# Thirty-two groups of four, with the first factor made on GpSimd

### Which function is being tuned?

```python
# x: 2 x 2048 x 512; ctx: 2 x 77 x 512; Ws, W: 512 x 512; w: 512
z = layernorm(x)
txt_proj  = einsum('btd,de->bte', ctx, Ws)
feat_proj = einsum('bfd,de->bfe', z, W)
h   = tanh(txt_proj[:, None] + feat_proj[:, :, None] + b)     # 2 x 2048 x 77 x 512
rho = einsum('bftd,d->bft', h, w) + mask
att = softmax(rho)                                            # over the 77 text columns
txt_h = einsum('bft,btd->bfd', att, ctx)
x = x + tanh(g_xattn) * (tanh(txt_h @ Wcw) * z + tanh(txt_h @ Wcb))
# then a gated feed-forward with weights and activations rounded to integers
x = x + tanh(g_ffn) * ffn(layernorm(x))
```

### What was edited?

Phase 5 has five groups in place of four, so there are 32 groups and 128 columns of 616 go that way. The product of four factors is no longer made as a polynomial with four coefficients (three combined steps and an addition) but as (E + c1), then three combined steps (E + c) * d. The first factor comes from GpSimd, except for each phase's first group and the second group of all, where VectorE makes it with an addition. The coefficients' tables on GpSimd fall away. Batch 1's tiles are normalised every five pieces in place of six, three quarters of the projection for phase 4 move to earlier pieces, and with them its exponential. The plan's assumed durations are changed. The spread of the down projection's scales now waits for the last quantised weights.

```diff
--- before.py
+++ after.py
@@ -42,7 +42,7 @@
     SLOT, NSLOT = 3 * S, 3
     EARLY, FIRST = 9, 6
     PHASES = B * EC
-    GROUPS = (3, 4, 4, 4, 4, 4, 4, 4)
+    GROUPS = (3, 4, 4, 4, 4, 5, 4, 4)
     MASK_STEPS = 1 + PHASES + sum(len(set(GROUPS[ph:ph + EC])) for ph in range(0, PHASES, EC))
     LIMIT = 10.5
     NG = sum(GROUPS)
@@ -53,6 +53,8 @@
     POOLED = [g + 1 < NG and PHASE_OF[g] // EC == PHASE_OF[g + 1] // EC for g in range(NG)]
     POOLED_TO = [sum(POOLED[:g]) for g in range(NG + 1)]
     TAILS_TO = [g - POOLED_TO[g] for g in range(NG + 1)]
+    OPENER = [g == GROUP0[PHASE_OF[g]] or g == 1 for g in range(NG)]
+    OPENERS_TO = [sum(OPENER[:g]) for g in range(NG + 1)]
     KG = -(-T // 32)
     Q4 = 4
     assert S == Q4 * 512 and B == 2 and D == Q4 * P and T <= 32 * KG
@@ -121,8 +123,7 @@
         scol = aux[:, 7168:7680]
 
         E_HOME = [ring[:, 8 * S:9 * S], late[:, 0:S]] * 2 + [ring[:, 8 * S:9 * S], aux[:, 2048:4096]] * 2
-        coef = aux[:, 7040:7040 + PHASES * 4 * GMAX].rearrange("p (s m g) -> p s m g", s=PHASES, m=4)
-        wterm = aux[:, 7168:7168 + PHASES * 16 * GMAX].rearrange("p (s m g i) -> p s m g i", s=PHASES, m=4, g=GMAX)
+        wterm = aux[:, 7040:7040 + PHASES * 16 * GMAX].rearrange("p (s m g i) -> p s m g i", s=PHASES, m=4, g=GMAX)
 
         ident = sb("ident", [P, P])
         identb = sb("identb", [P, P], bf16)
@@ -240,6 +241,8 @@
         pooled_ready = sem("pooled_ready")
         first_done = sem("first_done")
         prod_ready = sem("prod_ready")
+        base_ready = sem("base_ready")
+        base_first = sem("base_first")
         tanh_done = sem("tanh_done")
         shifted = sem("shifted")
         exp_done = sem("exp_done")
@@ -308,14 +311,14 @@
         CROW_AT, MASK_AT = 27, 10
         STATS_AT = {84 + 4 * i: i for i in range(BT)}
         CHAIN_AT = {148 + 2 * k: k for k in range(2)}
-        NORM_AT = {172 + 6 * i: i for i in range(BT)}
+        NORM_AT = {172 + 5 * i: i for i in range(BT)}
         MAX1_AT = {at + 2: i for at, i in NORM_AT.items()}
         TRANS_AT = {at + BEHIND: i for at, i in NORM_AT.items()}
         COPY_AT = {later(at): i for at, i in TRANS_AT.items()}
 
         FEATS, FEAT_AT = [], {}
         for ph in range(B * EC):
-            turns = {3: (-17, -9, 16, 26), 4: (10, 22, 34, 52), 5: (20, 30, 40, 50)}.get(ph, (10, 20, 30, 40))
+            turns = {3: (-17, -9, 16, 26), 4: (7, 17, 26, 37), 5: (20, 30, 40, 50)}.get(ph, (10, 20, 30, 40))
             for part in range(Q4):
                 if ph:
                     for k in range(EC):
@@ -346,8 +349,8 @@
         EXP_P = {ph: p for p, ph in EXP_E_AT.items()}
 
         def make_plan():
-            step, exp_e, clamp = 1.9, 1.9, 1.25
-            poly, recip, prod, pooled = 7.06, 14.16, 2.25, 4.65
+            step, exp_e, clamp = 1.9, 1.9, 2.45
+            poly, recip, prod, pooled = 4.72, 15.22, 2.25, 4.65
             lag, clock, free, pool_free = 2.5, 0.0, 8.0, 0.0
             acts, terms, ops, ends, starts = [], [], [], [], []
             for ph in range(PHASES):
@@ -460,6 +463,11 @@
             e3 = e_sb[:, c, :].rearrange("p (r t) -> p r t", r=Q4)
             return prods[c % 2], e3, crow[:, :, 1, :]
 
+        def c_of(g, i):
+            ph = PHASE_OF[g]
+            t = 4 * (g - GROUP0[ph]) + i
+            return ctab[:, ph % EC, ph // EC, t:t + 1]
+
         @block.sync
         def _(sp):
             def x_pair(g):
@@ -613,18 +621,12 @@
                 ones = bcast[:, 0:n * GMAX].rearrange("p (e g) -> p e g", e=n)
                 c = ctab[:, e0:e1, bt, :].rearrange("p e (g q i) -> p e g q i", q=2, i=2)
                 w = wterm[:, ph0:ph0 + n, :, :, :].rearrange("p e m g (q i) -> p e m g q i", q=2)
-                sm, pr, co = cpair[:, 0, 0:n, :, :], cpair[:, 1, 0:n, :, :], coef[:, ph0:ph0 + n, :, :]
+                sm, pr = cpair[:, 0, 0:n, :, :], cpair[:, 1, 0:n, :, :]
                 for q in range(2):
                     tt(sm[:, :, :, q], c[:, :, :, q, 0], c[:, :, :, q, 1], ALU.add)
                     tt(pr[:, :, :, q], c[:, :, :, q, 0], c[:, :, :, q, 1], ALU.mult)
-                tt(co[:, :, 3, :], sm[:, :, :, 0], sm[:, :, :, 1], ALU.add)
-                tt(co[:, :, 0, :], pr[:, :, :, 0], pr[:, :, :, 1], ALU.mult)
-                tt(co[:, :, 2, :], sm[:, :, :, 0], sm[:, :, :, 1], ALU.mult)
-                tt(co[:, :, 2, :], co[:, :, 2, :], pr[:, :, :, 0], ALU.add)
-                tt(co[:, :, 2, :], co[:, :, 2, :], pr[:, :, :, 1], ALU.add)
                 tt(w[:, :, 0, :, 0, 0], pr[:, :, :, 0], sm[:, :, :, 1], ALU.mult)
                 tt(w[:, :, 0, :, 1, 0], pr[:, :, :, 1], sm[:, :, :, 0], ALU.mult)
-                tt(co[:, :, 1, :], w[:, :, 0, :, 0, 0], w[:, :, 0, :, 1, 0], ALU.add)
                 for q in range(2):
                     for i in range(2):
                         tt(w[:, :, 1, :, q, i], c[:, :, :, q, i], pr[:, :, :, 1 - q], ALU.mult)
@@ -634,7 +636,7 @@
                         tt(w[:, :, 3, :, q, i], c[:, :, :, q, i], ones, ALU.mult)
                 for q in range(2):
                     for i in range(2):
-                        tt(w[:, :, 0, :, q, i], co[:, :, 0, :], ones, ALU.mult)
+                        tt(w[:, :, 0, :, q, i], pr[:, :, :, 0], pr[:, :, :, 1], ALU.mult)
                 for e in range(e0, e1):
                     row = wterm[:, EC * bt + e, :, :, :]
                     nc.gpsimd.tensor_scalar(row, row, wneg[:, e:e + 1], None, ALU.mult).then_inc(coef_ready, 1)
@@ -653,10 +655,22 @@
                 e = E_HOME[ph]
                 pool.wait_ge(lead_ready, g + 1)
                 pool.wait_ge(scored, max(POS[g, 0], POS[g - 1, 3] if g else 0) + 1)
-                pool.wait_ge(poly_step, 4 * (g + 1) + 4)
+                pool.wait_ge(poly_step, 3 * (g + 2))
                 nc.gpsimd.tensor_tensor(term(g, 2), term(g, 1), e, ALU.mult).then_inc(pooled_ready, 1)
                 pool.wait_ge(pooled_ready, 2 * POOLED_TO[g] + 1)
                 nc.gpsimd.tensor_tensor(term(g, 3), term(g, 2), e, ALU.mult).then_inc(pooled_ready, 1)
+
+            def base(g):
+
+                ph = PHASE_OF[g]
+                pool.wait_ge(ctab_ready, 1 if ph == 0 else 2)
+                pool.wait_ge(e_ready, ph + 1)
+                pool.wait_ge(poly_step, 3 * g)
+                if g >= 2:
+                    pool.wait_ge(lead_ready, g - 1)
+                    tails_done(pool, g - 2)
+                    pool.wait_ge(scored, POS[g - 2, 2] + 1)
+                nc.gpsimd.tensor_scalar(poly[g % 2], E_HOME[ph], 1.0, c_of(g, 1), ALU.mult, ALU.add).then_inc(base_ready, 1)
 
             clamp_text(0)
             pool.wait_ge(consts_one, 2)
@@ -668,6 +682,8 @@
             for g in range(NG):
                 if POOLED[g]:
                     pooled_terms(g)
+                if g + 2 < NG and not OPENER[g + 2]:
+                    base(g + 2)
                 if g == 0:
                     tables(0, 1, EC)
                 if g == 1:
@@ -1003,28 +1019,30 @@
             def x_poly(g):
 
                 ph = PHASE_OF[g]
-                j = g - GROUP0[ph]
                 e, d = E_HOME[ph], poly[g % 2]
                 if g == GROUP0[ph]:
                     dve.wait_ge(e_raw, ph + 1)
                     v.tensor_scalar(e, e, math.exp(-2 * LIMIT), math.exp(2 * LIMIT), ALU.max, ALU.min).then_inc(e_ready, 1)
                 dve.wait_ge(e_ready, ph + 1)
-                dve.wait_ge(coef_ready, ph + 1)
-                if g >= 2:
-                    dve.wait_ge(scored, POS[g - 2, 2] + 1)
-                    tails_done(dve, g - 2)
-                co = [coef[:, ph, m, j:j + 1] for m in range(4)]
-                v.scalar_tensor_tensor(d, e, co[3], e, ALU.add, ALU.mult).then_inc(poly_step, 1)
-                for k in (2, 1):
-                    dve.wait_ge(poly_step, 4 * g + 3 - k)
-                    v.scalar_tensor_tensor(d, d, co[k], e, ALU.add, ALU.mult).then_inc(poly_step, 1)
+                dve.wait_ge(ctab_ready, 1 if ph == 0 else 2)
+                if OPENER[g]:
+                    if g >= 2:
+                        dve.wait_ge(scored, POS[g - 2, 2] + 1)
+                        tails_done(dve, g - 2)
+                    v.tensor_scalar(d, e, c_of(g, 1), None, ALU.add).then_inc(base_first, 1)
+                    dve.wait_ge(base_first, OPENERS_TO[g] + 1)
+                else:
+                    dve.wait_ge(base_ready, g + 1 - OPENERS_TO[g])
+                for n, i in enumerate((0, 2)):
+                    if n:
+                        dve.wait_ge(poly_step, 3 * g + n)
+                    v.scalar_tensor_tensor(d, e, c_of(g, i), d, ALU.add, ALU.mult).then_inc(poly_step, 1)
 
             def x_recip(g):
-                d, ph = poly[g % 2], PHASE_OF[g]
-                j = g - GROUP0[ph]
-                dve.wait_ge(poly_step, 4 * g + 3)
-                v.tensor_scalar(d, d, coef[:, ph, 0, j:j + 1], None, ALU.add).then_inc(poly_step, 1)
-                dve.wait_ge(poly_step, 4 * g + 4)
```

(5 more changed lines are left out.)

### What does the profiler show before the change?

One profiled execution on the slowest core, in us unless ns is written; L12 is line 12 of the kernel. 1 busy time (PEld: TensorE's weight loads), 2 busy tenths in 40 slices (PEclk: granted clock), 3 DMA queues, 4 the chain that ended last, 5 costly groups with the idle time before them and its releaser, 6 DMA issues.

```text
span 1243.0 us, 17281 instructions
## 1 busy us (share of the span) xinstructions
PE 1047.8 (84%) x7117; PEld 326.8 (26%) x7139; DVE 1132.5 (91%) x966; ACT 1118.7 (90%) x741; POOL 347.4 (28%) x245
## 2 busy tenths in 40 slices
PE   7888679887967898689769977987767799999998
PEld 5322112121211221112112211221111464444543
DVE  7699999999999999899899999999999578888767
ACT  4999999999999999999999999999999655554795
POOL 5206963335333333033333332333353200000000
PEclk9999999999999999999999999998999999999999
DMA  7000101100001000000000001000000037532396
GB/s 248 2 17 1 35 17 60 47 31 1 18 26 35 26 1 20 16 1 1 1 18 18 17 18 41 24 25 24 1 1 1 27 86 210 143 88 69 117 354 215
DMA packets 44979, 65.14 MB, mean 52 GB/s; under 512 B 18875, under 2 KB 20939, under 8 KB 44901
## 3 DMA queue, kind: packets, MB, share of 16 engines
q1 hardware_dynamic: 44128, 63.72, 16.5%
q10 hardware_dynamic: 197, 0.32, 0.1%
q0 software_dynamic: 576, 0.01, 0.0%
HBM read 46.20 MB, written 14.16 MB: 49 GB/s over the span
## 4 chain that ended last, share of the span: by engine, by line
ACT 65%; PE 21%; DVE 6%; POOL 5%; issue 3%; DMA 0%; POOLq 0%; ACTq 0%; DVEq 0%
ACT big L786 63%; PE ps L1568 11%; PE ps L1585 6%; POOL aux L608 3%; PE ps L1444 2%; POOL big L657 1%; DVE bn L912 1%; POOL big L659 1%; PE ps L1360 1%; ACT big L769 1%; PE ps L1545 0%; DVE big L1020 0%; DVE big L1304 0%; DVE wgu L920 0%; ACT aux L769 0%
## 5 line engine op out<-in xcount | busy, mean ns | idle before, releaser
L786 ACT ACTIVATE big<-big,atxt 128x2048 f32<-128x2048 f32 x483 | 915.9, 1987 | 0.4 <-PE ps L1444 0.4
L1444 PE MATMUL ps<-big,wslide 128*32 128x512 f32 x3936 | 518.3, 614 | 161.6 <-ACT big L786 158.6
L1028 DVE RECIPROCAL big<-big 128x2048 f32<-128x2048 f32 x31 | 401.5, 12953 | 1.1
L1444 PEld LDWEIGHTS ps<-big,wslide 128*32 128x32 f32 x3936 | 91.5, 110 | 536.0 <-ACT big L786 447.0
L1444 PE MATMUL ps<-big,xflat 128*32 128x512 f32 x992 | 134.2, 614 | 15.7 <-POOL big L657 12.3
L1568 PE MATMUL ps<-aux,wgu 128*128 128x512 bf16 x666 | 146.0, 379 | 0.7
L1360 PE MATMUL ps<-big,aux 128*128 128x512 f32 x256 | 140.4, 638 | 1.5 <-ACT big L698 1.2
L657 POOL TENSOR_TENSOR big<-big 128x2048 f32<-128x2048 f32 x15 | 68.5, 4565 | 225.4 <-DVE big L1026 193.6
L833 ACT ACTIVATE aux<-ps,xflat 128x512 f32<-128x512 f32 x88 | 60.4, 687 | 68.8 <-PE ps L1568 64.0
L1020 DVE SCALAR_TENSOR_TENSOR big<-big,aux 128x2048 f32<-128x2048 f32 x46 | 108.2, 2352 | 1.6
L1568 PEld LDWEIGHTS ps<-aux,wgu 128*128 128x128 bf16 x680 | 66.5, 98 | 80.0 <-DMA aux<-aux 0.2
(11 more groups left out here) (200 smaller groups left out, 921.5 us busy)
## 6 DMA issues: line engine op xcount, KB each, us to landing
aux<-in_x_dram SPq DMA_DIRECT2D x96, 256.0 KB, 2.9
out_dram<-aux SPq DMA_DIRECT2D x32, 256.0 KB, 3.6
hidden_spill<-big SPq DMA_DIRECT2D x6, 768.0 KB, 4.5
big<-hidden_spill SPq DMA_DIRECT2D x6, 768.0 KB, 6.7
wgu<-in_x_dram SPq DMA_DIRECT2D x11, 256.0 KB, 7.4
aux<-in_L_ffn_w_gate_dram SPq DMA_DIRECT2D x11, 256.0 KB, 2.6
aux<-in_L_ffn_w_up_dram SPq DMA_DIRECT2D x11, 256.0 KB, 3.0
aux<-in_L_ffn_w_down_dram SPq DMA_DIRECT2D x4, 704.0 KB, 4.2
```

The source lines that it names most:

```text
L786: nc.scalar.activation(slot(a), feat[:, ph % 2, :], ACT.Tanh, bias=atxt[:, e, bt * T + t:bt * T + t + 1]).then_inc(tanh_done, 1)
L1028: v.reciprocal(d, d).then_inc(recip_ready, 1)
L1444: last = mm(bank(k)[32 * part:32 * part + 32, :], rows, piece[:, part * 512:(part + 1) * 512], start=opens, stop=True, skip_group_check=True)
```

### How long did it take before?

| | |
|---|---|
| measured time, median | 1245.12 us |
| the profiled execution's own time | 1245.07 us |
| its span | 1243.0 us |
| VectorE busy | 1132.5 us (91%) |
| ScalarE busy | 1118.7 us (90%) |
| TensorE matmuls busy | 1047.8 us (84%) |
| GpSimd busy | 347.4 us (28%) |
| chain of waits, by engine | ScalarE 65%, TensorE 21%, VectorE 6%, GpSimd 5% |

### What was expected?

ScalarE's tanh steps were taken to set the pace between 53 and 982 us, with VectorE not last. 1245.1 - 7.6 = 1237.5 us, range 1235.3 to 1241.5; the other changes were to add nothing on the path.

### Faster or slower?

Run time went up by 0.79%.

The changed kernel takes 1255.18 us (median; 1254.90 to 1255.69) against 1245.26 us for the kernel before, measured beside it: slower, ratio 1.0079 with a 95% interval of 1.0067 to 1.0091. The profiled execution has a span of 1253.4 us, 10.4 us more than before (the medians are 9.9 us apart).

A forecast was written before the change was run, and what follows sets the result against it.

The forecast's parts named there:

- ScalarE loses 7.6 us of work and it lies on the path: ScalarE's tanh, batch 1: four columns leave for the factor route, taking 4 x 1.896 = 7.6 us off the path.
- Batch 1's first reciprocal is done ahead of the exchange of the score banks and gives some 15 us of slack: VectorE between batches: the reciprocal, begun at 517.6 us before, moves ahead of the exchange; some 15 us of new slack.
- The fifth group uses 13.3 of VectorE's 14.0 us, plus the new slack, so VectorE isn't last: VectorE, batch 1: group costs 22.3 us, 13 lost additions save 16.6; net 5.7 plus ScalarE's 7.6 uses 13.3 us.
- VectorE waits little for GpSimd's first factor: GpSimd to VectorE, each group: first factor ready at 16.1 us, ahead of VectorE's own 17.6 us.
- the allowance of 4.57 us: GpSimd's first factor: assumed to cost as much as one product, 4.57 us, after two products of 9.15 us.
- The strongest case against the forecast: Batch 1: first factors wait for TensorE, 2.5 us late in 13 groups, 32 us against 16 slack; about 1254 us; slower 0.06.

### Why was the prediction wrong?

**The outcome.** The forecast was 1237.5 us, faster; it came out at 1255.18 us, slower, with 1245.26 before. The main cause is one place in VectorE's order. A plan, worked out from assumed durations, gives each step of VectorE its place among the 616 pieces that TensorE scores: the change's new durations, shorter for the first group, put the first group's reciprocal (12.95 us) ahead of a text bias of 0.28 us. TensorE waited 6.6 us for that bias and ScalarE, which paces the kernel, idled 10.5 us up to 186 us where it had idled 0.4. With the reciprocal put back one place, and nothing else, the changed kernel took 1247.31 us, 7.9 us less; in the kernel before, the reciprocal put ahead of the bias, and nothing else, made it 8.4 us slower (1253.76 against 1245.38).

**"ScalarE loses 7.6 us of work and it lies on the path."** The size was right: 479 tanh steps for 483, 1.896 us each. The step that failed was to let this saving arrive in full because ScalarE had hardly idled before. That it never idled was a property of the old order, and the new durations recomputed that order. The prediction read the durations only as costs of VectorE, and never asked which place each chore got. The Trainium skill says in PSUM — Partial Sum Buffer, section Engine vs sequencer instructions, that the queues of ScalarE, VectorE and GpSimd are strict FIFO, so what is issued first runs first. The trace agrees: the bias ran at 83.63 us, directly as the reciprocal ended, though TensorE had been waiting for it for some 6 us.

**"Batch 1's first reciprocal is done ahead of the exchange of the score banks and gives some 15 us of slack."** (The exchange is the point where the last piece of batch 0 is scored and batch 1 takes over.) It wasn't: the plan held it back, and it began at 528.72 us, after VectorE had waited 15.6 us. Worse, the slack would have been worth nothing here. With the first group's reciprocal put back and this one moved into that wait as well, VectorE was 16.4 us ahead at that point and the time stayed at 1247.08 us. VectorE waited 8.6 us for batch 0's softmax steps and then 6.9 us for ScalarE's exponential of phase 5, and began phase 5 at 619.2 us, against 619.4 without that move.

**"The fifth group uses 13.3 of VectorE's 14.0 us, plus the new slack, so VectorE isn't last."** The balance was drawn over all of batch 1, where only the stretch behind phase 5's exponential counts. There VectorE needed 364.3 us in place of 350.4, 13.8 us more. It also took off one addition too many: the new group was priced at 22.3 us without an addition, and yet counted among the 13 that lose one. Twelve lose it in batch 1, so the net cost was 6.9 us, not 5.7, and nine lose it in this stretch, where 22.3 - 9 x 1.28 = 10.8 us. Of the rest, 1.8 us are a small step of VectorE that ran long twice while GpSimd made a first factor, and 1.4 us are idle time (a wait of 3.3 us for a weight load was 0.3 us before; the others are 1.6 us shorter in sum). As ScalarE got faster meanwhile, VectorE ended last and the scores were complete 5.9 us after the last tanh, not 1.3. That cost more than was left of the gain: with only the first group's reciprocal put back, ScalarE lost 4.6 us there and 1.9 us in gaps after 900 us, and the kernel was at 1247.31 us, still above the 1245.38 of the kernel before. The cause is shown twice. With both reciprocals moved and the fifth group in phase 4, ahead of the exponential, the kernel took 1240.74 us; with the group left in phase 5, and that phase's projection and exponential ten places sooner, 1240.79 us.

**"VectorE waits little for GpSimd's first factor."** Right, and the allowance of 4.57 us was ample: 22 of 23 took 1.98 us, and no wait of VectorE for one shows in the trace. What they did cost VectorE is the 1.8 us above. The strongest case against the forecast, first factors that land late and a time of about 1254 us, didn't occur; that the kernel came out near that figure is chance, as it was slower for another reason. The range, 1235.3 to 1241.5 us, left no room for a new order of VectorE's work.

**What stays open.** With both losses mended the kernel, at 1240.8 us, is 3.3 us above the forecast. Gaps of ScalarE of 2.6 us at 173 us, where TensorE waits for a product that GpSimd begins as soon as its tables are done, and of 2.3 us ahead of phase 4's exponential, against 0.4 and 1.3 us before, make up 3.2 us. What mends them wasn't tried. Nor was either way out of the second loss tried without batch 1's first reciprocal moved ahead, so how much of the 6.3 us needs that move isn't known.

### What carries over to other kernels?

When a schedule is computed from assumed durations, a better duration is a reordering: compare the order of each engine's instructions before and after, and look for a short instruction that another engine waits for falling behind a long one. Draw an engine's balance not over the whole stage but from the last point where it must wait for the engine that sets the pace; here 16.4 us of slack gained ahead of such a point was gone at it, and the work added behind it was paid in full. The two ways out are to put the added work ahead of that point, or to move the point.

### What did the runs show of the hardware that was not expected?

GpSimd's instructions stretch while VectorE runs one with two tensor inputs. The same first factor (E + c over 128 x 2048) on GpSimd takes 3.97 us when it starts within VectorE's product and 1.98 us otherwise (after; GpSimd's timeline, with VectorE's product in the second line):

```profile
182.72 3.97 POOL L673 TENSOR_SCALAR big<-wd,ctab 128x2048 f32<-128x2048 f32 x1 [0.30 <-POOL big L661]
...
182.55 2.29 DVE L1059 TENSOR_TENSOR big<-big,wd 128x2048 f32<-128x2048 f32 x1 [1.12 <-POOL big L661]
...
204.14 1.98 POOL L673 TENSOR_SCALAR big<-wd,ctab 128x2048 f32<-128x2048 f32 x1 [0.30 <-PE ps L1463]
```

Product and factor behind one another give 182.55 + 2.29 + 1.98 = 186.8 us, and the factor ended at 186.7 us. Table steps of GpSimd over 15 elements that take 0.25 us elsewhere took 2.36 us under such an instruction of VectorE. It works the other way too. A step of VectorE over 128 x 2 elements that takes 0.17 us took 1.18 us when it began within a first factor of GpSimd's (second line), and both ended at 683.1 us; a second one took 0.98 us and ended with a first factor at 714.0 us:

```profile
681.95 1.18 DVE L1133 TENSOR_SCALAR wsc<-wsc 128x2 f32<-128x2 f32 x1
...
681.11 1.99 POOL L673 TENSOR_SCALAR big<-aux,ctab 128x2048 f32<-128x2048 f32 x1 [4.45 <-PE ps L1463]
```

The Trainium skill says in SBUF — State Buffer, section SBUF: two separate sides, that VectorE (with two SBUF inputs, or in a two-port mode) and GpSimd share one pair of ports under a lock held for the whole instruction. The trace agrees: in each of these cases the instruction that began second ended only after the first had, or with it. Of GpSimd's 60 products 59 ran within a reciprocal of VectorE, which has one input, and all took 4.53 to 4.60 us.
